# Projections of the second chunk moved into the first iteration, with a limit on the weight pieces under way

**Profiler page.** How to read it: one execution, slowest core, us unless ns; L and a number is a source line. 1 busy time by engine, 2 the same in 40 slices (tenths; PEclk the granted TensorE clock), 3 DMA queues, 4 the chain that set the end, 5 groups by cost and what they waited for, 6 DMA issues and landing times.

```text
span 1764.9 us, 40803 instructions; the slowest of 8 cores (1753.8 to 1764.9 us)
## 1 busy us (share of the span) xinstructions
PE 1651.5 (94%) x13108; PEld 950.1 (54%) x13108; DVE 1305.2 (74%) x2233; ACT 1110.5 (63%) x1589; POOL 587.2 (33%) x316
## 2 busy tenths in 40 slices
PE   2699999999999999579999999999999999999997
PEld 2477777777778777334444444444444444444443
DVE  5477678997767898577867778686777868777673
ACT  2456666666666666476766667666666766666662
POOL 4255655555565555312122221222212122221210
PEclk9799999999999999789999999999999999999999
DMA  9688666656666655633333333332333333333321
GB/s 301 197 227 232 174 176 170 163 157 174 169 174 176 167 159 161 203 96 106 128 95 115 102 122 113 102 126 93 123 102 117 116 100 117 99 125 106 105 86 62
DMA packets 175922, 248.68 MB, mean 141 GB/s; under 512 B 65888, under 2 KB 119040, under 8 KB 175584
## 3 DMA queue, kind: packets, MB, share of 16 engines
q1 hardware_dynamic: 175200, 245.73, 47.0%
q0 software_dynamic: 512, 0.35, 0.1%
HBM read 172.61 MB, written 64.88 MB: 135 GB/s over the span
## 4 chain that ended last, share of the span: by engine, by line
PE 83%; DVE 4%; issue 4%; SPq 4%; DMA 3%; ACT 2%; DVEq 0%; ACTq 0%
PE PY L777 24%; PE PH L768 24%; PE PYW L806 6%; PE PA L568 6%; PE PA L578 5%; PE PC L568 4%; PE PB L578 4%; SPq L336 3%; DMA W2Q<-Wg 1%; DMA scr_att<-GO 1%; PE PC L598 1%; PE PB L598 1%; PE PB L638 1%; PE PB L641 1%; PE PS L605 1%
## 5 line engine op out<-in xcount | busy, mean ns | idle before, releaser
L768 PE MATMUL PH<-W1Q,XNT 128*128 128x512 fp8e4 x2048 | 451.2, 381 | 13.4 <-DVE XNT L1120 12.0
L777 PE MATMUL PY<-W2Q,HQF 128*128 128x512 fp8e4 x2048 | 455.4, 381 | 5.0 <-DVE HQF L1105 5.0
L768 PEld LDWEIGHTS PH<-W1Q,XNT 128*128 128x128 bf16 x2048 | 201.2, 98 | 258.3 <-issue 19.5
L777 PEld LDWEIGHTS PY<-W2Q,HQF 128*128 128x128 bf16 x2048 | 201.1, 98 | 249.0 <-issue 9.3
L549 POOL TENSOR_TENSOR ATN<-ATBB,RR 128x1024 bf16<-128x1024 bf16 x32 | 60.8, 1901 | 558.5 <-DVE RR L1167 558.5
L1081 DVE SCALAR_TENSOR_TENSOR HG<-PH,A1ALL,B1BC 128x1024 f32<-128x1024 f32 x128 | 163.7, 1279 | 20.6 <-PE PH L768 20.0
L1423 ACT ACTIVATE HQI<-HG,QS 128x1024 int8<-128x1024 f32 x128 | 136.6, 1137 | 45.5 <-DVE QS L1176 45.5
L1088 DVE TENSOR_REDUCE HMX<-HG 128x1 f32<-128x1024 f32 x128 | 155.0, 1211 | 0.3 <-issue 0.3
L1414 ACT ACTIVATE DUMPB<-HG 128x1024 bf16<-128x1024 f32 x128 | 135.3, 1057 | 25.9 <-ACT HG L1408 24.8
L1408 ACT ACTIVATE HG<-HG 128x1024 f32<-128x1024 f32 x128 | 134.8, 1053 | 20.3 <-DVE HG L1081 19.7
L561 POOL TENSOR_TENSOR XB<-X,B2BC 128x1024 f32<-128x1024 f32 x32 | 75.3, 2354 | 214.6 <-DVE YOUT L1194 214.6
(11 more groups left out here) (186 smaller groups left out, 2697.1 us busy)
## 6 DMA issues: line engine op xcount, KB each, us to landing
X<-x SPq DMA_DIRECT2D x64, 512.0 KB, 4.9
WST<-w1t SPq DMA_DIRECT2D x64, 512.0 KB, 4.9
WST<-w2t SPq DMA_DIRECT2D x64, 512.0 KB, 4.1
scr_hq<-HQI SPq DMA_DIRECT2D x128, 128.0 KB, 1.8
HQS<-scr_hq SPq DMA_DIRECT2D x128, 128.0 KB, 3.0
y<-YOUT SPq DMA_DIRECT2D x32, 512.0 KB, 2.7
scr_g<-GO SPq DMA_DIRECT2D x32, 256.0 KB, 3.4
QZ<-QT SPq DMA_DIRECT2D x64, 128.0 KB, 6.0
```

Of the source, the lines that this page charges most:

```text
L768: m = e.matmul(PH[pr % 2][:, ns * 512:(ns + 1) * 512], XNT[c % 2][:, kt, :], W1Q[:, lo:lo + 512], start=(kt == 0), stop=(kt == 7))
L777: m = e.matmul(PY[:, ns * 512:(ns + 1) * 512], HQF[:, kt, :], W2Q[:, kt * E + ns * 512: kt * E + (ns + 1) * 512], start=(kt == 0), stop=(k ...
```

**Starting point.**

- time, median of 3 runs: 1766.64 us (1764.99 to 1767.26)
- the profiled execution's own time: 1766.47 us
- its span, slowest core (core 1): 1764.9 us; the 8 cores 1753.8 to 1764.9
- mean granted TensorE clock of the cores: 0.980 to 0.983 of full speed
- busy, share of the span: PE 94%, PEld 54%, DVE 74%, ACT 63%, POOL 33%
- chain that ended last: PE 83%, DVE 4%, issue 4%, SPq 4%, DMA 3%, ACT 2%
- HBM: 172.61 MB read, 64.88 MB written

**Task.**

```python
xn = layernorm(x)
q, k = l2norm(xn @ Wq), l2norm(xn @ Wk)      # 16 heads of 64
v = xn @ Wv
alpha = exp(-exp(A_log) * softplus(xn @ Wa + dt_bias))
cum = cumsum(log(alpha + 1e-8))
out = (q k^T * exp(cum_i - cum_j), causal) @ v
att = (rmsnorm(out) * rms_w * silu(xn @ Wg)) @ Wo
ffn = bitlinear(gelu(bitlinear(xn, w1, b1)), w2, b2)   # int8 rows, ternary weights
y = x + att + ffn
```

**Modification.** Loads: at most four weight pieces are under way, and the rows of chunks 0 and 1 are asked for first. `Wa` is laid out on the host so that it is read in rows of 128. VectorE normalises and copies the rows of chunk 1 before it casts weights, with some of its memsets put later; chunk 1's rows are turned in `PBT`. TensorE makes K, Q and V of chunk 1 in iteration 0, each right behind that of chunk 0, and iteration 1 makes only its G. ScalarE copies them out in iteration 0, each copy ahead of its casts of the next matrix. The diff, cut:

```diff
 # SyncE
+            if n >= 4:
+                e.wait_ge(d_stg[(n - 4) % 16], 16 * ((n - 4) // 16 + 1))
...
         load_x(0)
         e.dma_start(out=IDB[:], in_=dIdb).then_inc(d_idb, 16)
-        for n in range(8):
-            load_p(n)
-        for n in range(8, 16):
-            load_p(n)
         load_x(1)
-        for n in range(16, 32):
+        for n in range(32):
             load_p(n)
 # GpSimd
-        e.dma_start(out=WST[0][:, 0:128].rearrange("p (k h) -> p k h", h=H),
-                    in_=dWa.rearrange("(k p) h -> p k h", p=128)).then_inc(d_wa, 16)
+        e.dma_start(out=WST[0][:, 0:128], in_=dWa).then_inc(d_wa, 16)
 # TensorE
         turn(PAT, XN, 8, s_tx)
+        e.wait_ge(s_xn, 2)
+        turn(PBT, XN, 8, s_tx)
...
-                turned(PA, WK, c, s_k)
+                if c != 1:
+                    turned(PA, WK, c, s_k)
...
+                if c == 0:
+                    e.wait_ge(s_xnt, 2)
+                    e.wait_ge(s_kt, 1)
+                    turned(PA, WK, 1, s_k)
...
-                turned(PC, WQ, c, s_q)
+                if c != 1:
+                    turned(PC, WQ, c, s_q)
...
                 if c == 0:
+                    e.wait_ge(s_qt, 1)
+                    turned(PC, WQ, 1, s_q)
                     for p in range(2):
                         e.wait_ge(s_cast[p], 12)
-                if o >= 0:
+                    plain(PB, WV, 0, s_v)
+                    e.wait_ge(s_vb, 1)
+                    plain(PB, WV, 1, s_v)
+                elif c >= 2:
                     e.wait_ge(s_ob, o + 1)
-                elif c:
-                    e.wait_ge(s_vb, c)
-                plain(PB, WV, c, s_v, (s_kz, a + 1) if a >= 0 else None)
+                    plain(PB, WV, c, s_v, (s_kz, a + 1))
 # VectorE
         front1(0)
         front2(0)
+        front1(1)
         rows(0)
+        front2(1)
+        e.memset(RD[:], 0.0).then_inc(s_init, 1)
+        rows(1)
...
         project(0)
+        for t in (KZ, QZ, M, MSB):
+            e.memset(t[:], 0.0).then_inc(s_init, 1)
 # ScalarE
         front_a(0)
+        front_a(1)
...
         project(0)
         e.wait_ge(d_const, NCONST)
         e.activation(out=ALOGB[:], in_=ALOGB[:], func=AF.Exp).then_inc(s_nea, 1)
+        for c in range(2):
+            e.wait_ge(s_k, c + 1)
+            e.copy(out=KT[c][:], in_=PA[:]).then_inc(s_kt, 1)
         project(1)
...
             if c == 0:
+                e.wait_ge(s_q, 2)
+                e.copy(out=QT[1][:], in_=PC[:]).then_inc(s_qt, 1)
                 project(2)
...
             if c == 0:
+                e.wait_ge(s_v, 2)
+                e.copy(out=VB[1][:], in_=PB[:]).then_inc(s_vb, 1)
                 project(3)
```

More of the change, by code:

```diff
@@ L46, in build_program @@
     dWo = nc.dram_tensor("Wo", [E, E], F32, kind="ExternalInput").ap()
-    dWa = nc.dram_tensor("Wa", [E, H], F32, kind="ExternalInput").ap()
+    dWa = nc.dram_tensor("Wa", [128, 128], F32, kind="ExternalInput").ap()
     dAlog = nc.dram_tensor("A_log", [1, H], F32, kind="ExternalInput").ap()
@@ L470, in pool @@
             e.dma_start(out=dst, in_=src).then_inc(d_const, 16)
-        e.wait_ge(s_init, 16)
+        e.wait_ge(s_init, 12)
         for lo, base in ((48, 0), (112, -64)):
@@ L618, in pe @@
                 e.wait_ge(s_xnt, c + 1)
-                if c:
+                if c >= 2:
                     e.wait_ge(s_gb, c)
-                turned(PA, WK, c, s_k)
+                if c != 1:
+                    turned(PA, WK, c, s_k)
                 if c == 0:
@@ L657, in pe @@
                         e.wait_ge(s_cast[p], 8)
-                elif o < 0:
-                    e.wait_ge(s_qt, c)
-                turned(PC, WQ, c, s_q)
+                if c != 1:
+                    turned(PC, WQ, c, s_q)
             if 0 <= a < NCH - 1:
@@ L665, in pe @@
                 else:
-                    e.wait_ge(s_vb, c)
+                    e.wait_ge(s_vb, 2)
                 turn(PBT, KT[a % 2], 8, s_tk)
@@ L670, in pe @@
                     e.wait_ge(s_kt, c + 1)
+                    if c == 1:
+                        e.wait_ge(s_gb, 1)
                 else:
@@ L692, in pe @@
                 if c == 0:
+                    e.wait_ge(s_qt, 1)
+                    turned(PC, WQ, 1, s_q)
                     for p in range(2):
                         e.wait_ge(s_cast[p], 12)
-                if o >= 0:
+                    plain(PB, WV, 0, s_v)
+                    e.wait_ge(s_vb, 1)
+                    plain(PB, WV, 1, s_v)
+                elif c >= 2:
                     e.wait_ge(s_ob, o + 1)
-                elif c:
-                    e.wait_ge(s_vb, c)
-                plain(PB, WV, c, s_v, (s_kz, a + 1) if a >= 0 else None)
-            if c + 1 < NCH:
+                    plain(PB, WV, c, s_v, (s_kz, a + 1))
+            if 1 <= c < NCH - 1:
                 e.wait_ge(s_xn, c + 2)
[L702 to L705, removed]
+                e.wait_ge(s_e, 2 * a + 1)
                 turn(PAT, XN, 8, s_tx)
@@ L719, in pe @@
                         e.wait_ge(s_cast[p], 16)
-                    e.wait_ge(s_kt, 1)
+                    e.wait_ge(s_kt, 2)
                 else:
                     e.wait_ge(s_e, 2 * a + 1)
-                plain(PA, WG, c, s_g, (s_xnt, c + 2) if c + 1 < NCH else None)
+                plain(PA, WG, c, s_g, (s_xnt, c + 2) if 1 <= c < NCH - 1 else None)
                 e.wait_ge(s_stg, c + 1)
@@ L735, in pe @@
                     e.wait_ge(s_vb, c + 1)
+                    if c == 1:
+                        e.wait_ge(s_kz, 1)
                 else:
@@ L844, in rows @@
                 e.wait_ge(s_g, j - 1)
-            e.tensor_copy(out=XNT[j % 2][:].rearrange("p k t -> p (k t)"), in_=PAT).then_inc(s_xnt, 1)
-        for t, v in ((BLKF, 0.0), (SELB, 0.0), (KZ, 0.0), (QZ, 0.0), (RD, 0.0), (M, 0.0), (MSB, 0.0), (STG, 0.0),
-                     (ONES, 1.0), (C1E5, 1e-5), (C1E6, 1e-6), (C1E8, 1e-8), (CL10, LN2_10)):
+            e.tensor_copy(out=XNT[j % 2][:].rearrange("p k t -> p (k t)"), in_=PBT if j == 1 else PAT).then_inc(s_xnt, 1)
+        for t, v in ((BLKF, 0.0), (SELB, 0.0), (STG, 0.0), (ONES, 1.0), (C1E5, 1e-5), (C1E6, 1e-6),
+                     (C1E8, 1e-8), (CL10, LN2_10)):
             e.memset(t[:], v).then_inc(s_init, 1)
-        e.wait_ge(s_init, 13)
+        e.wait_ge(s_init, 8)
         e.memset(STG[:, 48:64], 1.0).then_inc(s_init, 1)
@@ L1240, in act @@
         z = {k: v[:] for k, v in SZ.items()}
-        e.wait_ge(s_init, 16)
+        e.wait_ge(s_init, 11)
         def front_a(c):
@@ L1310, in act @@
             if c < NCH:
-                e.wait_ge(s_k, c + 1)
                 if c >= 2:
+                    e.wait_ge(s_k, c + 1)
                     e.wait_ge(s_s, 2 * (c - 1))
@@ L1315, in act @@
                     e.wait_ge(s_ksq, c - 1)
-                e.copy(out=KT[c % 2][:], in_=PA[:]).then_inc(s_kt, 1)
+                    e.copy(out=KT[c % 2][:], in_=PA[:]).then_inc(s_kt, 1)
                 e.wait_ge(s_za, c + 1)
@@ L1347, in act @@
                 p = c % 2
-                e.wait_ge(s_q, c + 1)
                 if c >= 2:
@@ L1352, in act @@
                     e.wait_ge(s_qsq, c - 1)
-                e.copy(out=QT[p][:], in_=PC[:]).then_inc(s_qt, 1)
+                if c != 1:
+                    e.wait_ge(s_q, c + 1)
+                    e.copy(out=QT[p][:], in_=PC[:]).then_inc(s_qt, 1)
             if 0 <= a < NCH:
@@ L1369, in act @@
             if c == 0:
+                e.wait_ge(s_q, 2)
+                e.copy(out=QT[1][:], in_=PC[:]).then_inc(s_qt, 1)
                 project(2)
             weights(c, 2)
-            if c < NCH:
+            if c < NCH and c != 1:
                 e.wait_ge(s_v, c + 1)
@@ L1518 @@
         "Wq": f32(L0_attn_Wq), "Wk": f32(L0_attn_Wk), "Wv": f32(L0_attn_Wv),
-        "Wg": f32(L0_attn_Wg), "Wo": f32(order(np.asarray(L0_attn_Wo), 8, 1)), "Wa": f32(L0_attn_Wa),
+        "Wg": f32(L0_attn_Wg), "Wo": f32(order(np.asarray(L0_attn_Wo), 8, 1)), "Wa": f32(np.asarray(L0_attn_Wa).reshape(8, 128, H).transpose(1, 0, 2).reshape(128, 128)),
         "A_log": f32(L0_attn_A_log).reshape(1, H),
```

**After the run.** New time over old: 1.0033, so close to no change.

The change makes the kernel slower: 1772.13 us against 1765.60 us (medians), a ratio of 1.0033 with a 95% interval of 1.0021 to 1.0044, about 6 us.

A forecast was written before the change was run, and what follows sets the result against it. TensorE (94% busy) bounds nearly the whole span, but weights bind where the change acts. A gate projection 2 us later and iteration 1 shorter by 6 us net -4 us: 1762.5 us, range 1756 to 1769.

The forecast's parts named there:

- a gate projection of chunk 0 that starts 2 us later: In iteration 0: ScalarE's order of casts and copies puts this start near 70 us, costing 2 us.
- an iteration 1 that is 6 us shorter: Moving K, Q and V of chunk 1 out leaves iteration 1 an estimated 12 us of 18.3, saving 6.
- The start of the first round: In the weight loading: Wk complete near 22 us instead of 28.65, with three rounds of ScalarE's work following.
- about 16 us from one matrix to the next: Four casts at 1.05 us, a cold projection (5.8), a copy (about 1), a warm projection (3.7) and a copy.
- Less the first casts: Deduction named for the three rounds after Wk that put the gate projection near 70 us; no size given.
- 13.3 us for 4 MB: Weight loading: time for 4 MB to arrive at 296 GB/s, shorter than ScalarE's round of about 16 us.
- 11 us of matmuls: In iteration 1: three projections of chunk 1 (K, Q, V) at 3.7 us each move into iteration 0's gaps.
- 12 us for what stays: Estimated length of iteration 1 afterwards, with exponentials, score chain and four weight pieces on ScalarE remaining.
- The way to the other side: Slower transfers or cold second projections: gate projection near 78 us, 6 of 10 us recovered, 1770.5 us; chance of slower 0.18.
- iterations 2 and 3 could take back the gain: These iterations wait for stores behind Wo pieces and could undo iteration 1's saving; no size or separate chance given.

**Why the prediction was wrong.**

The prediction was 1762.5 us, 4 us faster; the kernel took 1772.1 us, 6 us slower. It added a gate projection of chunk 0 that starts 2 us later and an iteration 1 that is 6 us shorter. The first was right in its cause and too small; the second failed in its mechanism, as the chain that sets the length of iteration 1 was never followed.

**Main cause of the loss: the order of ScalarE's program.** The change makes K, Q and V of chunk 1 while weights load, but ScalarE must copy each of these second projections before it casts its four pieces of the next matrix. On TensorE the distance from one matrix to the next became 16.4, 15.7 and 16.3 us (medians of the starts 24.7, 41.1, 56.9, 73.1), where the kernel before, held by its transfers, had 12.5 to 13.6. The gate projection of chunk 0 started at 73.1 us in place of 67.1, with its weights already in memory and no transfer running from 70 to 80 us. With the casts put ahead of the second copies, and nothing else, it started at 66.2 us and the kernel took 0.9995 of the time before (0.9974 to 1.0017), in place of 1.0033. That is the loss.

**The start of the first round was mis-sized.** The prediction took about 16 us from one matrix to the next, by ScalarE's order, and the trace confirmed it (on the slowest core 15.99, 15.97 and 16.33 us). It then put the gate projection near 70 us, 2 us later than the 68.1 us of the slowest core before. That is 22 + 3 x 16: it let the first round begin when Wk was complete, at an estimated 22 us. On the slowest core after the change the last piece of Wk came at 24.4 us, its cast took 1.0 us, and K started at 25.7 us. From there three rounds give 74.0 us, 5.9 us later than before. "Less the first casts" stands in the prediction but not in its sum. Its 13.3 us for 4 MB is short as well: 4.19 MB at 296 GB/s take 14.2 us, which still leaves the round of 16 us the longer.

**The saving in iteration 1 is the step that failed.** This was the larger error: 6 us expected, and 0.9 us lost instead (19.5 us before, 20.4 us after, from the end of the gate projection to the first matmul of chunk 2; the best core saved 1.4 us). The prediction took 11 us of matmuls off and kept 12 us for what stays, by a guess at the exponentials, the score chain and ScalarE's weight pieces, with no chain followed through. What sets the length is a serial chain from the decay inputs of chunk 1 to the staged decays and the rows of chunk 2, over VectorE, ScalarE and TensorE. It took 10.6 us before, beside the matmuls of Q, V and G (79.65 to 90.28 us), and it takes 13.6 us on most cores after (81.77 to 95.34), with 2.8 us ahead of it and 3.3 to 5.0 us behind it. It grew since more of its small operations fell beside GpSimd's and were held until those ended: one small copy (`WC`) took 1.89 us in both kernels, but an early operation of the chain (`za`) rose from 0.18 to 1.30 us and the last one ahead of the rows (`STG`) from 0.17 to as much as 1.69 us. With two GpSimd operations (3.3 us) left out, the chain took 9.5 us and iteration 1 became 4.2 us shorter; with those left out and the casts first, the kernel took 0.9969 of the time before (0.9944 to 0.9993). On four of the eight cores the lower clock in the last half of the gate projection of chunk 1 added some 1.5 us more.

**The way to the other side that was named had its size and not its cause.** It gave 1770.5 us through fewer transfers under way or cold second projections. Neither happened: the second projections ran at 3.6 to 3.7 us, and the limit of four pieces, with the rows of chunk 1 asked for earlier and Wa in longer rows, made the kernel before faster by itself, 0.9975 (0.9965 to 0.9986). The changed kernel without the limit took 1.0048 of the time before, against 1.0033 with it, and the intervals overlap. So the change consists of loads that gain about 4 us and a move of projections that loses about 10 us (1.0033 against 0.9975). The order of ScalarE accounts for 7 us of that, at the start of the gate projection. For the other 3 us no cause is shown, and they lie within the interval of the kernel with the casts first (0.9974 to 1.0017).

**That iterations 2 and 3 could take back the gain** was said as a caution. There was no gain to take back. From chunk 2 to chunk 5 the kernel took 66.9 us before and 65.1 us after, and 65.1 to 68.3 us in the variants, which is too wide a spread for one profile each to say more.

Two things stay open: which of the three edits of the loads gives their gain, and how long iteration 1 would be with the decay chain of chunk 1 moved into iteration 0 along with its projections, which was not tried.

**What to carry to other kernels.**

When matmuls are moved into the gaps of a loading phase, look at which engine must copy their results out, and whether that engine also prepares the next weights: a copy that waits for the new work must stand behind the casts that the old work needs, or the load rate is no longer the limit. Before matmuls are counted as saved in the place they leave, follow the longest chain of small operations there from its first input to the last, since it was hidden behind them; here 11 us of matmuls were moved away from beside a chain that then set the length of the iteration. Make the parts of a change separately when they can be: here a gain of 0.25% lay under a loss of nearly 0.6%.

**What the runs showed of the hardware.**

Small VectorE operations were held to the end of a running GpSimd operation, not merely slowed: a copy of 128 x 16 took 1.89 us beside GpSimd's squares of Q and 0.17 us with those squares left out; beside a GpSimd operation of 3.60 us the `za` operation ended 0.03 to 0.04 us after it in both traces. The Trainium skill states in "SBUF — State Buffer", section "SBUF: two separate sides", that VectorE and GpSimd share a pair of ports as an exclusive lock, held for the whole instruction, and that this concerns VectorE operations with two inputs in SBUF or in a two-port mode. By that rule, the trace agrees: `za` has two inputs in SBUF and was held for 1.30 us, and `z`, with one of its two inputs in PSUM, took 0.17 us beside the same GpSimd operation.

K started at 28.0 us in the kernel before (median of the cores) and at 24.4 to 26.6 us in the five profiles with at most four pieces of 512 KB under way, the rows of chunk 1 asked for earlier and Wa in longer rows. Without the limit, the other two kept, it was 26.1 us, so no run shows that the limit is what made K earlier. Nor did the limit make the four matrices later: in the kernel before with the new loads the gate projection started at 66.0 us against 67.1, though the rate in the first 65 us was lower, 290 against 300 GB/s (medians over the cores).

The clock, on core 5 of the changed kernel: the first projections of Q and V and the gate projection, after 5.0 to 5.2 us without a matmul, took 5.0 to 6.3 us at a mean granted clock of 0.56 to 0.72; the second ones of Q and V, 0.7 to 1.3 us after the last matmul, took 3.6 to 3.7 us at 1.00. So the work that was moved did run at the higher of the two levels (1.2 and 2.4 GHz). The first K projection, after 11.6 us without a matmul, took 5.3 us, although the profile shows a granted clock of 1.00 for it; why is not shown.
